# Sparse graph attention on one Trainium2 core: rows with many neighbours in ten lists of 64 instead of four of 128, mixed on TensorE

## The chip, the core and the metric

The kernel runs on one core of one Trainium2 chip. The time is the device time of one execution in microseconds (us), the median of the runs. Engines are named as in the profile: PE is TensorE (PEld its weight loads), DVE is VectorE, ACT is ScalarE, POOL is GpSimd, SP is SyncE.

## What is computed

One graph attention layer over 8192 nodes with 128 features, with a layer norm ahead of it. The adjacency is a dense 8192 x 8192 matrix of int32 (256 MB) in which one entry in 2048 is set, so a row has about four neighbours.

```python
h = jnp.maximum(_layernorm(x, axis=-1), 0.0)
s_i, s_j = h @ attn[:128], h @ attn[128:]
e = leaky_relu(s_i + s_j.T, negative_slope=0.2)
e = e + jnp.where(adj > 0, 0.0, -1e9)
out = x + softmax(e, axis=1) @ h
```

## The kernel before

**Tiles and pairs.** Row 64 q + t lies on partition q in tile t; 64 tiles make 32 pairs. SP loads each tile's part of the adjacency as two halves of 2 MB into a ring of five (`load_pair`, L417); a slot is loaded again when ACT has read it. ACT turns a half into one-byte signs and counts them (`sign_tile`, L623), PE packs the signs of eight chunks of 1024 columns into one word per column offset (`pack_tile`, L1460), and DVE takes the eight greatest words of each quarter (`max_tile`, L780) and from them up to eight neighbours of each row (`find_pair`, ends with the ids at L832). The rows of h with their scores lie in a table in HBM (`h_table`, 132 floats a row). POOL gathers a pair's neighbours with twelve indirect DMAs (`gather_pair`, L527): four slots of each row's own and four that the two rows of a partition share. Two pairs later DVE scores them (`score_pair`, from L991), ACT takes the exponential, and DVE adds them up (`weigh_mix`, `add_row`, L1034 to L1042). Of the last three pairs PE does the sum, with diagonals that ACT writes (`mix_pair`, L1500). SP stores the rows.

**Lists.** A row for which the slots don't suffice is flagged (`flag_pair`) and gets a place in a list: PE counts the flags (`rank_pair`), DVE makes one-hot columns (`key_pair`), and PE adds the row's candidate words into the PSUM tile `listing` at its place (`list_pair`, L1486). A list covers eight pairs and has 128 places, one on each partition, with DEEP = 16 slots. When it closes, `find_deep` (L1064 to L1097) finds the ids, POOL gathers a slot of all places with each indirect DMA into `near_m` (`gather_m`, L538) and the rows of x (L543), `score_deep` (L1102 to L1113) and `exp_m` on ACT make the weights, `add_deep` (L1119 to L1139) adds up sixteen products on DVE, and POOL scatters the rows to the output (`store_m`, L552). For the lists that close at pairs 8, 16 and 24, POOL takes four gathers behind the gathers of each of four pairs, and DVE scores and mixes six pairs after the closing. The fourth list's sixteen gathers follow pair 31's, and DVE mixes it at the very end.

**Rows without neighbours** (the lonely rows) get a dense softmax: DVE makes their scores (`lone_part`, L1224 to L1232), PE sums (`lone_matmuls`, L1537), for early rows in pairs 26 to 30, for late ones at the end. A loop for rows that fit nowhere (the far loop, L1597 and on) passes once even with no such row.

**What sets the order.** Every engine runs its program in the order in which it is written, and waits on semaphores. DVE's loop over the pairs is the one to follow; of pair p it does:

```python
max_tile(2 * p)
if m >= 0 and p % SEG == DEEP_MIX: score_deep(m)
for g in mixes: score_pair(g)            # g = p - 2
if m >= 0 and p % SEG == DEEP_MIX: add_deep(m)
max_tile(2 * p + 1)
key_pair(p - 1); find_pair(p)
weigh_mix(g); add_row(g, 0); flag_pair(p)
if m >= 0 and p % SEG == 0: find_deep(m)
add_row(g, 1)
```

POOL takes `gather_pair(p)` when the ids of pair p stand, and the list's gathers behind it.

Of the kernel before, what the change touches and what calls it, by code (L numbers as in the profile page):

```python
# [5 lines left out]
def graph_attention_kernel(nc: bass.Bass, x: bass.AP, adj: bass.AP, attn: bass.AP, out: bass.AP):  # L6
# [6 lines left out]
    P = 128  # L13
# [39 lines left out]
    SEG = 8  # L53
    SEGS = PAIRS // SEG
    DEEP = 16
# [4 lines left out]
    DEEP_PARTS = (4, 4, 4, 4)  # L60
    DEEP_MIX = 6
# [39 lines left out]
    with ctx:  # L101
# [15 lines left out]
        mixed_m = sb("mixed_m", [P, 2, D], fp32)  # L117
# [16 lines left out]
        ident = sb("ident", [P, P], fp32)  # L134
        entry = sb("entry", [P, P], fp32)
# [43 lines left out]
        best_m = sb("best_m", [P, DEEP], fp32)  # L179
        unused_m = sb("unused_m", [P, DEEP], fp32)  # L180
# [14 lines left out]
        total_m = sb("total_m", [P, 1], fp32)  # L195
        inv_m = sb("inv_m", [P, 1], fp32)
        weight_nm = sb("weight_nm", [P, DEEP], fp32)
# [86 lines left out]
        place_at = rank[:, 256:258]  # L284
        lone_total = rank[:, TILES:TILES + 8]
# [8 lines left out]
        consts = sem("consts")  # L294
        near_zeroed = sem("near_zeroed")
# [45 lines left out]
        scoring_m = sem("scoring_m")  # L341
        below_m_ready = sem("below_m_ready")
        weight_m_ready = sem("weight_m_ready")
        mixing_m = sem("mixing_m")
# [47 lines left out]
        SCORE_M = 4  # L392
        MIX_M = 19
# [12 lines left out]
        def _(sp):  # L406
# [31 lines left out]
            with sp.Fori(0, tiles) as t:  # L438
                with sp.Fori(0, parts) as c:
# [8 lines left out]
                    sp.dma_start(far_x, x_t[:, ds(t, 1), :].rearrange("p o d -> p (o d)")).then_inc(far_x_in, 16)  # L448

        @block.gpsimd  # L450
        def _(pool):
# [5 lines left out]
            nc.gpsimd.memset(ident[:, :], 0.0)  # L457
            nc.gpsimd.memset(place_w[:, :], UNIT).then_inc(consts, 1)
# [16 lines left out]
            nc.gpsimd.memset(near[:, :, :, :], 0.0).then_inc(near_zeroed, 1)  # L475
            for c in range(CHUNKS):
                nc.gpsimd.memset(code_mask[:, c:c + 1], 2 ** SHIFTS[c] * WORDS + WORDS - 1)
# [3 lines left out]
            nc.gpsimd.iota(entry[:, :], pattern=[[1, P]], base=-int(FAR), channel_multiplier=0,  # L481
# [9 lines left out]
            pool.wait_ge(near_zeroed, 2)  # L491
            nc.gpsimd.memset(fill[:, 0:1], float(WORDS // 2))
# [39 lines left out]
            def gather_m(m, slots):  # L532
# [9 lines left out]
                if slots[-1] == DEEP - 1:  # L542
                    pool.indirect_dma_start(  # L543
                        out=x_m[:, :], out_offset=None, in_=x,
                        in_offset=bass.IndirectOffsetOnAxis(ap=row_m[:, m % 2:m % 2 + 1], axis=0),
                        bounds_check=last_row, oob_is_err=False).then_inc(x_m_in, 16)

            def store_m(m):
                pool.wait_ge(mixed_m_ready, m + 1)
                for e in range(2):  # L550
                    pool.wait_ge(stored[e], 16 * (m + 1) * SEG // 2)
# [1093 lines left out]
```

## Time and profile before

| | us |
|---|---|
| median of 3 runs (814.96 to 816.96) | 816.77 |
| the profiled execution | 814.28 |
| its span, from the first to the last instruction | 812.5 |
| DVE busy in the span | 617.1 |
| ACT busy | 534.3 |
| POOL busy | 505.1 |
| PE busy | 376.8 |

The profile is of one execution. A row of a timeline has the start in us from the span's start, the busy time in us, the engine, the line, the operation and its tiles (out<-in), their shapes, how many instructions are merged (x), and in brackets the idle time of the engine ahead of it and what ended it.

### The profile page before, as it was taken

How to read it: one execution, taken by the hardware profiler on the slowest of the kernel's cores; microseconds unless marked ns; L12 is line 12 of the kernel's file. 1: busy time of each engine (PE TensorE's matmuls, PEld its weight loads, DVE VectorE, ACT ScalarE, POOL GpSimd, SP SyncE). 2: the span in 40 equal slices, each digit the busy share in tenths (PEclk: the TensorE clock that was granted, in tenths of full speed). 3: DMA queues.
4: the chain of work that ended last, by engine and by line, in shares of the span. 5: the costliest groups of instructions: out<-in, count | busy, mean ns of one | idle time of the engine just before them, and what ended most of it. 6: DMA issues, size and time to landing. Idle time of an engine off the chain costs nothing.

```text
span 812.5 us, 6431 instructions
## 1 busy us (share of the span) xinstructions
PE 376.8 (46%) x1378; PEld 169.3 (21%) x1378; DVE 617.1 (76%) x2041; ACT 534.3 (66%) x411; POOL 505.1 (62%) x526
## 2 busy tenths in 40 slices
PE   1545334344343444434443444434444544656764
PEld 1322111111110111111110111111111212434753
DVE  6898188777768667698759666698769799899843
ACT  4985676766766666676676666676675767767430
POOL 6720777755556777755547677655547767765772
PEclk9876665555555555555555555555555555876787
DMA  8999999999999999999999999999999999993120
GB/s 336 399 409 418 389 406 409 408 412 409 402 411 412 407 409 409 404 407 407 413 405 407 407 408 409 407 413 412 414 412 410 408 409 409 408 409 126 41 53 6
DMA packets 39719, 301.59 MB, mean 371 GB/s; under 512 B 10682, under 2 KB 17149, under 8 KB 22272
## 3 DMA queue, kind: packets, MB, share of 16 engines
q1 hardware_dynamic: 24032, 277.04, 84.0%
q0 software_dynamic: 15360, 23.88, 8.5%
q10 hardware_dynamic: 288, 0.26, 0.1%
q8 instruction: 11, 0.18, 0.1%
q14 instruction: 28, 0.23, 0.1%
HBM read 303.76 MB, written 8.98 MB: 385 GB/s over the span
## 4 chain that ended last, share of the span: by engine, by line
DMA 76%; issue 10%; ACT 5%; PE 4%; DVE 3%; POOL 0%; DVEq 0%; ACTq 0%
DMA adj_ring<-in_adj_dram 75%; ACT sign_ring L623 4%; PE words L1537 2%; ACT h_all L635 2%; PE words L1500 1%; DVE one_hot L735 1%; DMA x_all<-in_x_dram 1%; PE words L1460 0%; PE words L1496 0%; DVE cand L780 0%; PE words L1614 0%; PE listing L1486 0%; POOL out_dram L568 0%; PE words L1518 0%; ACT terms L630 0%
## 5 line engine op out<-in xcount | busy, mean ns | idle before, releaser
L623 ACT ACTIVATE sign_ring<-adj_ring,half_neg 128x4096 fp8e3<-128x4096 int32 x128 | 474.9, 3711 | 219.3 <-DMA adj_ring<-in_adj_dram 215.4
L527 POOL DMA_INDIRECT near<-h_table,near_id x384 | 391.7, 1020 | 230.6 <-issue 123.2
L1460 PE MATMUL words<-sign_ring,pack_w 128*128 128x512 bf16 x512 | 224.1, 589 | 355.8 <-ACT sign_ring L623 355.8
L780 DVE MAX8 cand<-words 128x8 f32<-128x256 f32 x256 | 91.0, 418 | 112.8 <-PE words L1460 112.5
L1460 PEld LDWEIGHTS words<-sign_ring,pack_w 128*128 128x128 bf16 x512 | 54.6, 126 | 522.1 <-ACT sign_ring L623 452.7
L1039 DVE TENSOR_REDUCE sums<-terms 128x128 f32<-128x1024 f32 x58 | 112.1, 1933 | 2.0
L538 POOL DMA_INDIRECT near_m<-h_table,id_m x64 | 64.7, 1012 | 19.5 <-issue 19.2
L1034 DVE TENSOR_TENSOR terms<-near,weight 128x512 f32<-128x512 f32 (+1 forms) x87 | 73.4, 871 | 0.0
L1451 PE MATMUL words<-place,place_w 128*128 128x512 bf16 x128 | 61.6, 582 | 3.6 <-DVE key L946 3.6
L1486 PEld LDWEIGHTS listing<-cand,one_hot 128*128 128x128 f32 x128 | 33.0, 317 | 10.8 <-issue 7.5
L1441 PE MATMUL listing<-h_all 128*1 128x128 f32 x128 | 19.3, 324 | 22.7 <-ACT h_all L635 22.7
L1486 PE MATMUL listing<-cand,one_hot 128*128 128x34 f32 x128 | 27.6, 358 | 0.2 <-DVE one_hot L950 0.2
L1537 PE MATMUL rank<-h_all,x_all 128*64 128x129 f32 x128 | 21.7, 351 | 4.6 <-DVE key L946 4.6
L623 ACT ACTIVATION_READ_ACCUMULATOR sign_ring<-adj_ring,half_neg 128x1 f32 x128 | 23.8, 186 | 0.0
L797 DVE TENSOR_TENSOR terms<-cand_i,code_mask 128x512 int32<-128x512 int32 x31 | 21.5, 693 | 1.1
L1537 PEld LDWEIGHTS rank<-h_all,x_all 128*64 128x64 f32 x128 | 21.0, 186 | 4.9 <-DVE key L946 4.9
L1042 DVE SCALAR_TENSOR_TENSOR x_all<-sums,inv,x_all 128x128 f32<-128x128 f32 x58 | 20.4, 352 | 2.1
L766 DVE TENSOR_TENSOR near<-h_all,terms 128x2048 f32<-128x2048 f32 x8 | 21.4, 2681 | 0.0
L991 DVE TENSOR_SCALAR score<-near,h_all 128x8 f32<-128x8 f32 x32 | 6.9, 217 | 17.9 <-DMA near<-h_table,near_id 17.9
L501 POOL TENSOR_SCALAR h_all<-x_all,terms 128x128 f32<-128x128 f32 x16 | 13.0, 823 | 11.6 <-DVE terms L752 11.6
L635 ACT ACTIVATE h_all<-x_all,terms 128x128 f32<-128x128 f32 x48 | 18.8, 479 | 2.1 <-DVE terms L752 2.1
L1441 PEld LDWEIGHTS listing<-h_all 128*1 128x1 f32 x128 | 12.4, 99 | 30.0 <-issue 17.2
(293 smaller groups left out, 525.3 us busy)
## 6 DMA issues: line engine op xcount, KB each, us to landing
adj_ring<-in_adj_dram SPq DMA_DIRECT2D x128, 2048.0 KB, 24.6
near<-h_table,near_id POOLq DMA_INDIRECT x384, 6.4
h_table<-h_all POOLq DMA_DIRECT2D x4, 1056.0 KB, 14.9
x_all<-in_x_dram SPq DMA_DIRECT2D x4, 1024.0 KB, 9.3
out_dram<-x_all SPq DMA_DIRECT2D x30, 128.0 KB, 23.9
near_m<-h_table,id_m POOLq DMA_INDIRECT x64
out_dram<-x_all ACTq DMA_DIRECT2D x2, 128.0 KB, 2.4
adj_ring<-h_table SPq DMA_DIRECT2D x1, 132.0 KB
```

The source lines that it names most:

```text
L527: pool.indirect_dma_start(out=near[:, p % RING, k, :], out_offset=None, in_=table, in_offset=bass.IndirectOffsetOnAxis(ap=near_id[:, p % I ...
L538: pool.indirect_dma_start(out=near_m[:, k, :], out_offset=None, in_=table, in_offset=bass.IndirectOffsetOnAxis(ap=id_m[:, k:k + 1], axis=0 ...
L623: nc.scalar.activation(bytes_of, adj_ring[:, n % HALVES, :].rearrange("p (d r i) -> p d r i", r=2, i=WORDS), ACT.Sign, bias=half_neg[:, :] ...
L635: nc.scalar.activation(h_all[:, t, 0:D], x_all[:, t, :], ACT.Relu, bias=shift[:, t:t + 1], scale=rstd[:, t:t + 1]).then_inc(h_ready, 1)
L780: last = nc.vector.max(out=cand[:, p % 2, t % 2, 8 * q:8 * q + 8], in_=words[t % 3][:, q * PART:(q + 1) * PART])
L1034: nc.vector.tensor_tensor(terms[:, at, :], near[:, e, slots, 0:D], weight[:, g % 2, weights].unsqueeze(2).broadcast_to([P, at.stop - at.st ...
L1039: nc.vector.tensor_reduce(sums[:, a, :], terms[:, :, :].rearrange("p k d -> p d k"), AX.X, ALU.add).then_inc(mixing, 1)
L1441: last = nc.tensor.matmul(listing[0:1, 0:D], h_all[:, t, ONE:ONE + 1], h_all[:, t, 0:D], start=(t == 0), stop=(t == TILES - 1))
L1451: nc.tensor.matmul(at[:, k * BANK:(k + 1) * BANK], place_w[:, :], place[:, k * BANK:(k + 1) * BANK], start=True, stop=False)
L1460: last = nc.tensor.matmul(at[:, k * BANK:(k + 1) * BANK], pack_w[:, d, :], twins[:, o + k * BANK:o + (k + 1) * BANK], start=False, stop=(d ...
L1486: last = nc.tensor.matmul(listing[:, 0:REC], one_hot[:, p % 2, a, :], cand[:, p % 2, a, :], start=(p % SEG == 0 and a == 0), stop=(p % SEG ...
L1537: last = nc.tensor.matmul(lone_sum[b], part[:, k * e:(k + 1) * e], h_all[:, c * lt + k, 0:ONE + 1], start=(first and k == 0), stop=(final ...
```

## The change

There are now ten lists, that close after pairs 2, 5, 8, 11, 14, 18, 21, 25, 28 and 32. Each has 64 places (PLACES); a row sits on partitions r and 64 + r, with eight slots (DEEP) on each: the eight greatest codes on the lower one, the next eight on the upper one. So a list takes eight gathers, four behind the gathers of the pair after its last one and four behind those of the next pair. The two partitions of a row exchange their greatest score by a product on PE with a part of the identity (`swap_deep`), DVE lowers by the greater (`lower_deep`), and after ACT's exponential DVE spreads the weights into eight matrices of 128 x 64 with a folded identity (`spread_deep`). PE multiplies them with the gathered rows, which mixes, folds the two halves and sums the weights in one accumulation (`mix_deep`); DVE divides and adds x (`end_deep`). The score stands two pairs after the closing, the mix three. The last list is scored, spread and mixed on PE ahead of the far loop, between and behind the two rows of pair 31. The waits for the last scatters move from POOL to SP.

The core of the diff:

```diff
-    SEG = 8
-    SEGS = PAIRS // SEG
-    DEEP = 16
+    ENDS = (2, 5, 8, 11, 14, 18, 21, 25, 28, 32)
+    STARTS = (0,) + ENDS[:-1]
+    SEGS = len(ENDS)
+    FOUND = {ENDS[m]: m for m in range(SEGS - 1)}
+    PLACES = P // 2
+    DEEP = 8
-    DEEP_PARTS = (4, 4, 4, 4)
-    DEEP_MIX = 6
+    DEEP_PARTS = {0: range(0, 4), 1: range(4, 8)}
...
         @block.sync
...
+            sp.wait_ge(stored_m, 16 * SEGS)
+            sp.wait_ge(lone_stored[0], 16)
+            sp.wait_ge(lone_stored[LAST], 16)
...
         @block.gpsimd
...
             for p in range(PAIRS):
-                if p >= SEG and p % SEG == DEEP_MIX:
-                    store_m(p // SEG - 1)
+                if p < PAIRS - 1 and p - 3 in FOUND:
+                    store_m(FOUND[p - 3])
                 if p < PAIRS - 1:
                     gather_pair(p)
...
-                m = p // SEG - 1
-                if m >= 0 and p % SEG < len(DEEP_PARTS):
-                    at = sum(DEEP_PARTS[:p % SEG])
-                    gather_m(m, range(at, at + DEEP_PARTS[p % SEG]))
+                for late, slots in DEEP_PARTS.items():
+                    if p - late in FOUND:
+                        gather_m(FOUND[p - late], slots)
             gather_m(SEGS - 1, range(0, DEEP))
+            store_m(SEGS - 2)
             load_lone(LAST)
...
         @block.scalar
...
                 sign_tile(2 * p, (0,))
                 exp_step(p - 1)
+                if p - 3 in FOUND:
+                    exp_m(FOUND[p - 3])
                 sign_tile(2 * p, (1,))
                 sign_tile(2 * p + 1, (0,))
-                if p >= SEG and p % SEG == DEEP_MIX:
-                    exp_m(p // SEG - 1)
...
         @block.vector
...
+            def lower_deep(m):
+                dve.wait_ge(swapped_m, m + 1)
+                nc.vector.tensor_tensor(peak_m[:, :], top_m[:, :], other_m, ALU.max).then_inc(peak_m_ready, 1)
+                dve.wait_ge(peak_m_ready, m + 1)
+                nc.vector.tensor_scalar(below_m[:, :], leaky_m[:, :], peak_m[:, 0:1], None, ALU.subtract) \
+                    .then_inc(below_m_ready, 1)
+            def spread_deep(m):
+                dve.wait_ge(weight_m_ready, m + 1)
+                dve.wait_ge(consts_m, 2)
+                form = [P, DEEP, PLACES]
+                nc.vector.tensor_tensor(spread_m[:, :, :], fold[:, :].unsqueeze(1).broadcast_to(form),
+                                        weight_m[:, :].unsqueeze(2).broadcast_to(form), ALU.mult) \
+                    .then_inc(spread_m_ready, 1)
+            def end_deep(m):
+                dve.wait_ge(summed_m, m + 1)
+                nc.vector.reciprocal(inv_m[0:PLACES, :], sum_m[:, ONE:ONE + 1]).then_inc(inv_m_ready, 1)
...
+                nc.vector.scalar_tensor_tensor(mixed_m[:, :], sum_m[:, 0:D], inv_m[0:PLACES, 0:1], x_m[0:PLACES, :],
+                                               ALU.mult, ALU.add).then_inc(mixed_m_ready, 1)
...
                 if p == PAIRS - 1:
                     weigh_pair(BODY)
+                    end_deep(SEGS - 2)
                 max_tile(2 * p)
...
-                if m >= 0 and p % SEG == DEEP_MIX:
-                    score_deep(m)
+                if p - 2 in FOUND:
+                    score_deep(FOUND[p - 2])
                 for g in mixes:
                     if g < BODY:
                         score_pair(g)
-                if m >= 0 and p % SEG == DEEP_MIX:
-                    add_deep(m)
+                if p < PAIRS - 1 and p - 3 in FOUND:
+                    end_deep(FOUND[p - 3])
                 max_tile(2 * p + 1)
                 if 1 < p < PAIRS - 1:
+                    dve.wait_ge(ranked, p)
+                    if p - 2 in FOUND:
+                        lower_deep(FOUND[p - 2])
                     key_pair(p - 1)
...
-                if m >= 0 and p % SEG == 0:
-                    find_deep(m)
+                if p - 2 in FOUND:
+                    spread_deep(FOUND[p - 2])
+                if p in FOUND:
+                    find_deep(FOUND[p])
...
             weigh_pair(BODY + 2)
+            score_deep(SEGS - 1)
+            lower_deep(SEGS - 1)
+            spread_deep(SEGS - 1)
...
-            score_deep(SEGS - 1)
-            add_deep(SEGS - 1)
+            end_deep(SEGS - 1)
             lone_end(LAST)
...
         @block.tensor
...
+            def swap_deep(m):
+                pe.wait_ge(consts_m, 2)
+                pe.wait_ge(top_m_ready, m + 1)
+                nc.tensor.matmul(other_m[0:PLACES, :], ident[:, PLACES:P], top_m[:, :], start=True, stop=True)
+                nc.tensor.matmul(other_m[PLACES:P, :], ident[:, 0:PLACES], top_m[:, :], start=True, stop=True) \
+                    .then_inc(swapped_m, 1)
+            def mix_deep(m):
+                pe.wait_ge(spread_m_ready, m + 1)
+                pe.wait_ge(near_m_in, 16 * DEEP * (m + 1))
+                for k in range(DEEP):
+                    last = nc.tensor.matmul(sum_m, spread_m[:, k, :], near_m[:, k, 0:ONE + 1],
+                                            start=(k == 0), stop=(k == DEEP - 1))
+                last.then_inc(summed_m, 1)
...
                 pack_tile(2 * p)
                 if p > 2:
                     list_pair(p - 2)
+                if p - 3 in FOUND:
+                    wait_rank_bank(p - 1)
+                    mix_deep(FOUND[p - 3])
                 if p == PAIRS - 1:
                     rank_pair(p - 1)
                 pack_tile(2 * p + 1)
+                if p - 2 in FOUND:
+                    wait_rank_bank(p - 1)
+                    swap_deep(FOUND[p - 2])
...
             lone_matmuls(LAST, 0)
-            mix_pair(BODY + 2)
+            mix_pair(BODY + 2, (0,))
+            pe.wait_ge(sizes_ready, 1)
+            swap_deep(SEGS - 1)
+            mix_pair(BODY + 2, (1,))
+            mix_deep(SEGS - 1)
             pe.wait_ge(pair_mixed, PAIRS)
```

The wait at the head of `score_deep` is for all DEEP gathers of the list, before and after: `dve.wait_ge(near_m_in, 16 * DEEP * (m + 1))`. The gathers and scatters of list rows of x now name 64 partitions. The folded identity `fold` is written by POOL among the constants.

## Rows read from the trace of the kernel before

**Rows 1.** The page: span, and shares of the chain that ended last

```profile
span 812.5 us, 6431 instructions
...
DMA 76%; issue 10%; ACT 5%; PE 4%; DVE 3%; POOL 0%; DVEq 0%; ACTq 0%
```

**Rows 2.** Waits of the whole run: us in total, times, longest us

```profile
DVE cand L780 <- PE words L1460: 112.5, 27, 7.3
```

**Rows 3.** Timeline of DVE, end of pair 9 and first part of pair 10

```profile
259.01 0.17 DVE L832 TENSOR_TENSOR near_id<-offset,unused 128x12 int32<-128x12 f32 x1
...
267.66 1.42 DVE L780 MAX8 cand<-words 128x8 f32<-128x256 f32 x4
...
270.15 0.17 DVE L1007 TENSOR_TENSOR below<-leaky,top 128x16 f32<-128x16 f32 x1
276.59 1.43 DVE L780 MAX8 cand<-words 128x8 f32<-128x256 f32 x4 [6.27 <-PE words L1460]
...
281.73 0.17 DVE L832 TENSOR_TENSOR near_id<-offset,unused 128x12 int32<-128x12 f32 x1
```

**Rows 4.** Timeline of DVE, the ids of pair 5 and of pair 30

```profile
169.00 0.17 DVE L832 TENSOR_TENSOR near_id<-offset,unused 128x12 int32<-128x12 f32 x1
...
737.00 0.17 DVE L832 TENSOR_TENSOR near_id<-offset,unused 128x12 int32<-128x12 f32 x1
```

**Rows 5.** Timeline of POOL, start of pair 3's gathers, then pair 9 and its list gathers

```profile
130.74 1.00 POOL L527 DMA_INDIRECT near<-h_table,near_id  x1 [0.31 <-issue]
...
259.45 1.00 POOL L527 DMA_INDIRECT near<-h_table,near_id  x1 [2.22 <-DVE near_id L832]
...
275.67 1.00 POOL L538 DMA_INDIRECT near_m<-h_table,id_m  x1 [0.30 <-issue]
...
279.57 1.00 POOL L538 DMA_INDIRECT near_m<-h_table,id_m  x1 [0.30 <-issue]
```

**Rows 6.** The page's DMA issues: number, median us from issue to landing

```profile
near<-h_table,near_id POOLq DMA_INDIRECT x384, 6.4
```

**Rows 7.** DMA issues from 730 to 813 us, same columns

```profile
near<-h_table,near_id POOLq DMA_INDIRECT x24, 2.6
```

**Rows 8.** Timeline of DVE, score of list 2 (pair 30), search of list 3

```profile
723.75 0.36 DVE L1102 TENSOR_SCALAR score_m<-near_m,si_m 128x16 f32<-128x16 f32 x1
...
724.56 0.17 DVE L1111 TENSOR_REDUCE top_m<-leaky_m 128x1 f32<-128x16 f32 x1
...
764.90 0.18 DVE L1064 CAST cand_m<-listing 128x32 int32<-128x32 f32 x1
...
768.01 0.17 DVE L1097 TENSOR_TENSOR id_m<-offset_m,absent_m 128x16 int32<-128x16 f32 x1
```

**Rows 9.** Groups by line and form: busy us, mean ns | idle before

```profile
L1034 DVE TENSOR_TENSOR terms<-near,weight 128x512 f32<-128x512 f32 x58 | 37.3, 685 | 0.0
```

**Rows 10.** Timeline of DVE, lonely rows in pairs 28 and 31, last tile's maxima

```profile
679.41 1.22 DVE L1224 TENSOR_TENSOR x_all<-x_all,h_all 128x1024 f32<-128x1024 f32 x1
...
746.97 0.28 DVE L1243 TENSOR_TENSOR x_all<-x_all,rank 64x129 f32<-64x129 f32 x1
...
753.55 1.43 DVE L780 MAX8 cand<-words 128x8 f32<-128x256 f32 x4 [0.89 <-PE words L1460]
```

**Rows 11.** Timeline of PE, sums of lonely rows, pair 31's second row

```profile
733.43 6.50 PE L1537 MATMUL rank<-h_all,x_all 128*64 128x129 f32 x32 [1.54 <-DVE key L946]
...
772.70 7.21 PE L1537 MATMUL words<-h_all,adj_ring 128*16 128x129 f32 x64
...
782.17 1.95 PE L1500 MATMUL words<-near,adj_ring 128*128 128x128 f32 x16
```

**Rows 12.** Timeline of POOL, the last list's first gather, the last scatter

```profile
768.94 0.99 POOL L538 DMA_INDIRECT near_m<-h_table,id_m  x1 [0.30 <-issue]
...
803.53 0.98 POOL L568 DMA_INDIRECT out_dram<-adj_ring  x1 [0.32 <-DVE adj_ring L1256]
```

**Rows 13.** Stretch 742 to 748: us, busy us by engine, PEclk, DMA share, GB/s

```profile
742.00:748.00 6.00, 1.32 (x10) 0.91 (x9) 5.58 (x17) 4.14 (x4) 4.48 (x6) 0.83 0.15 41
```

More of the change, by code:

```diff
@@ L457, in _ @@
             nc.gpsimd.memset(ident[:, :], 0.0)
+            nc.gpsimd.memset(fold[:, :], 0.0)
             nc.gpsimd.memset(place_w[:, :], UNIT).then_inc(consts, 1)
@@ L475, in _ @@
             nc.gpsimd.memset(near[:, :, :, :], 0.0).then_inc(near_zeroed, 1)
+            for at in (-PLACES, 0):
+                nc.gpsimd.affine_select(out=fold[:, :], in_=fold[:, :], compare_op=ALU.not_equal, fill=1.0,
+                                        base=at, pattern=[[-1, PLACES]],
+                                        channel_multiplier=1).then_inc(consts_m, 1)
+                pool.wait_ge(consts_m, 1 if at < 0 else 2)
             for c in range(CHUNKS):
@@ L480, in _ @@
             nc.gpsimd.memset(fresh[:, :], 0.0)
-            nc.gpsimd.iota(entry[:, :], pattern=[[1, P]], base=-int(FAR), channel_multiplier=0,
+            nc.gpsimd.iota(entry[:, :], pattern=[[0, 2], [1, PLACES]], base=-int(FAR), channel_multiplier=0,
                            allow_small_or_imprecise_dtypes=True)
@@ L491, in _ @@
             pool.wait_ge(near_zeroed, 2)
+            nc.gpsimd.memset(near_m[:, :, ONE:ONE + 1], 1.0)
             nc.gpsimd.memset(fill[:, 0:1], float(WORDS // 2))
@@ L1060, in find_deep @@
                 f = FIND_M * m
-                dve.wait_ge(listed, SEG * m + SEG)
+                dve.wait_ge(listed, ENDS[m])
                 if m > 1:
@@ L1081, in find_deep @@
                 dve.wait_ge(find_m, f + 7)
-                nc.vector.max(out=best_m[:, 8:16], in_=rest_m[:, :]).then_inc(find_m, 1)
+                nc.vector.max(out=best_m[PLACES:P, :], in_=rest_m[PLACES:P, :]).then_inc(find_m, 1)
                 dve.wait_ge(find_m, f + 8)
@@ L1124, in add_deep @@
+            def end_deep(m):
+                dve.wait_ge(summed_m, m + 1)
+                nc.vector.reciprocal(inv_m[0:PLACES, :], sum_m[:, ONE:ONE + 1]).then_inc(inv_m_ready, 1)
+                dve.wait_ge(inv_m_ready, m + 1)
+                dve.wait_ge(x_m_in, 16 * m + 16)
                 if m > 0:
                     dve.wait_ge(stored_m, 16 * m)
-                for k in range(DEEP):
-                    acc = mixed_m[:, k % 2, :]
-                    if k < 2:
-                        ins = nc.vector.tensor_scalar(acc, near_m[:, k, 0:D], weight_nm[:, k:k + 1], None, ALU.mult)
-                    else:
-                        dve.wait_ge(mixing_m, s + 1 + k)
-                        ins = nc.vector.scalar_tensor_tensor(
-                            acc, near_m[:, k, 0:D], weight_nm[:, k:k + 1], acc, ALU.mult, ALU.add)
-                    ins.then_inc(mixing_m, 1)
@@ L1482, in list_pair @@
                 pe.wait_ge(hot_ready, 2 * p + 2)
-                if p % SEG == 0 and p > 0:
-                    pe.wait_ge(find_m, FIND_M * (p // SEG))
+                if p in FOUND:
+                    pe.wait_ge(find_m, FIND_M * (FOUND[p] + 1))
                 for a in range(2):
                     last = nc.tensor.matmul(listing[:, 0:REC], one_hot[:, p % 2, a, :], cand[:, p % 2, a, :],
-                                            start=(p % SEG == 0 and a == 0), stop=(p % SEG == SEG - 1 and a == 1))
+                                            start=(p in STARTS and a == 0), stop=(p + 1 in ENDS and a == 1))
                 last.then_inc(listed, 1)
+            def swap_deep(m):
[11 more added lines that the diff above has]
+                last.then_inc(summed_m, 1)
             def mix_pair(g, rows=(0, 1)):
```

70 lines of the change are left out of this document (31 added, 39 removed).

## The prediction

> **What bounds the kernel now.** I read the page first. The execution that it shows took 814.28 us, 0.3% under the median of 816.77; its span is 812.5 us, and what lies around the span is 1.8 us. Three quarters of the chain that ended last are the adjacency's DMAs [rows 1]: the matrix streams in, half a tile at a time, and everything else follows it. The waits of the whole run say how closely: VectorE (DVE) waited 112.5 us in 27 pairs for PE's words of a tile, so some 4 us a pair [rows 2]. That is DVE's whole reserve in a pair, and the number on which this prediction turns.
>
> The timeline of DVE shows one pair after another. In pair 9 the ids of the twelve gathers are written at 259.01 to 259.18. DVE then mixes an older pair, takes the maxima of pair 10's first tile at 267.66, scores, and is through at 270.32. The words of the second tile come 6.3 us later; from the start of its maxima (276.59) to the end of the next ids (281.90) is 5.3 us [rows 3]. So DVE needs 11.1 us (259.18 to 270.32) and 5.3 us, 16.4 in all, of a pair period that is 22.7 us: the ids of pair 5 and pair 30 start at 169.00 and 737.00, 25 pairs apart [rows 4].
>
> POOL is the other engine to watch. It issues pair 9's twelve gathers from 259.45 on, and after them, from 275.67 to 279.57, four gathers of a list, 1.30 us each [rows 5]. A gather lands 6.4 us after its issue while the stream runs [rows 6], and 2.6 us after it once the stream is over [rows 7]. The kernel before asks for a list's rows no sooner than six pairs after the list closes, so nobody waits for this.
>
> **The change part by part.** Of a list that closes with pair F-1 (F is an entry of ENDS), POOL now issues gathers 0 to 3 behind pair F's twelve, gathers 4 to 7 behind pair F+1's twelve, and DVE's score of the list stands in pair F+2, ahead of the older pair's score, the second tile's maxima and the next ids. DVE is in order, so all of that, and POOL's next twelve gathers, queue behind this one wait.
>
> The wait in numbers: from the end of pair F+1's ids POOL needs 12 gathers and 3 more steps to issue the last of the list, 19.5 us, and 6.4 for its landing: 25.9. The trace shows the same for its own first list: ids at 259.18, last of the four at 279.57, landing near 286.0 [rows 3, 5]. DVE asks after 11.1 - 1.3 = 9.8 us. **It stands still for 16 us, once a list, with a reserve of 6.3 us a pair.**
>
> Does it recover before the next list? I add up one cycle from list to list with DVE already late, so that no tile is missing:
> - Pair F, from its ids on: POOL issues the store of the list before, 12 gathers and 4 of the list: 17 x 1.30 + 0.3 = 22.4 us. DVE beside it needs 11.1, the list's search 3.3 (764.90 to 768.18 [rows 8]) and 5.3 = 19.7, so POOL binds.
> - Pair F+1: 25.9 to the landing of the last list gather.
> - Pair F+2: score of the list 1.0 (723.75 to 724.73 [rows 8]), of the pair 1.3, lowering by the peak 0.4 (two such small instructions), maxima to ids 5.3: 8.0.
> - Pair F+3, the next F where a list has three pairs: 11.1, the spread 0.7 (one product of 128x512 [rows 9]), the list's end 0.5 (a reciprocal and one product), 5.3: 17.6.
>
> That is 73.9 us where the stream needs 3 x 22.7 = 68.2: DVE and POOL fall back 5.7 us with each list of three pairs. One of four pairs has 16.4 more, 90.3 against 90.9, and gives 0.6 back. **DVE and POOL waiting on each other take the stream's place as the bound.**
>
> The first list: POOL is through with pair 2 at 130.74 [rows 5]. Four list gathers bring it to 135.9, pair 3's twelve to 151.5, the last list gather issues at 155.4 and lands at 161.8; 8.0 later, at 169.8, pair 4's ids stand, and 17.6 after them, at 187.4, pair 5's: 18.2 us after the 169.2 of before [rows 4]. From F = 5 to 14 are three cycles (+17.1), to 18 one of four pairs (-0.6), to 21 +5.7, to 25 -0.6, to 28 +5.7: 45.5 late. The rows without neighbours add work to DVE in pairs 24 to 28, now hidden in the reserve: four parts of three instructions of 1.2 us and smaller ones [rows 10]. POOL's time covers about half of it; one part (3.7), and 2.5 of the rest, lies in the open: +6, 51.5 late at pair 28. Pairs 28 and 29 of the last such list end with pair 30's ids: 22.4 + 1 + 25.9 + 8.0 = 57.3 in place of 45.4, 63.4 late: 737.17 + 63.4 = 800.6.
>
> From there to the maxima of the last tile: 9.8 us to the early rows' sum (737.17 to 746.97 [rows 4, 10]) with the spread 0.7, the sum 0.3, PE's mix of the list in 16 passes at 0.20 (32 passes in 6.50 us at 733.43 [rows 11]) 3.2, its end 0.5, maxima 1.4, key and search of row a 2.7: 18.6, so 819.2, where before the last tile's maxima start at 753.55 [rows 10]: **+65.7 us**.
>
> The end after that: POOL starts the last list at 768.94 [rows 12], some 0.5 later in these terms, and its eighth gather issues at 778.5 and lands between 781.1 and 784.9. Score 1.0, swap on PE 0.4, pair 31's second row 2.2 (782.17 [rows 11] and its start), the mix in 16 passes at 0.11 (64 passes in 7.21 us [rows 11]) 1.8: 786.5 to 790.3, where before PE is free at 784.12. I take the middle, +4. PE sets the end there (its lone matmuls release the last store, 803.53 [rows 12]), so DVE's 3.75 us of additions and POOL's eight gathers that go away return nothing. The last waits move from POOL to SP: POOL's last issue ends at 804.51, 8.0 us ahead of the span's end, and its wait for the landing (2.6 us from the issue [rows 7], so 1.6 from its end) may come to lie beside what POOL does to finish; between 0 and 1.6, I take 1. Together +3.
>
> What costs nothing: the constants on POOL lie ahead of its long wait for the first rows; ACT's exponential of the list holds back signs in pair F+3, but DVE needs 11 us to get there and the half tile (3.7 us) and its words (1.9) fit; the 28 DMAs more on POOL are in the cycle above where they count. If ACT's or PE's cover were gone, some 1 us a list would come on top, 9 us: the upper end. **Sum: 814.3 + 65.7 + 3 = 883 us.**
>
> **One price from both sides.** The landing decides: 6.4 us beside the stream, 2.6 without it [rows 6, 7]. The stream would still need 68.2 of 73.9 us, so its DMAs are in flight nearly always, and I take 6.4. With 2.6 the first ids of pair 5 stand at 183.6 (14.4 late), the cycle has 70.1 us (+1.9, and -4.4 for four pairs), pair 28 is 13.2 + 6 late and pair 30 26 to 27; with 2.3 to the last tile and 3 at the end that is 846. The Trainium skill's page "DMA: Bandwidth & Descriptors", in the section "Anatomy of one DMA — SWDGE (gpsimd) path", puts a DMA that POOL issues at a fixed 2.0 us plus bytes at 436 GB/s, so about 2.2 us for 128 rows of 528 bytes; by it the sum would be near 843 us. The trace agrees with it only after the stream (2.6), and beside the stream shows nearly three times as much.
>
> **Rivals.** (1) The stream runs dry so often that list gathers land in 2.6 us: 846, as above. The rule of the Trainium skill's page "DMA: Bandwidth & Descriptors" (same section) comes to this one. Against it: 92% of the cycle is needed for the stream. Chance 0.12. (2) The wait is covered after all, because the second four gathers come earlier than I read the order; the stream stays the bound and the end's +3 remains, with up to 4 us for POOL's DMAs in the stream: about 819. Rows 5 speak against it. Chance 0.06. (3) Faster: from 742 to 748 ACT still waits for the stream while the DMA share is 0.15 [rows 13], so very few of the sixteen engines trail and set its end. The folded lists put most fetched rows on the lower 64 partitions. If the trailing engine serves upper ones, it sheds list rows: at most 48 gathers of 8 rows of 528 bytes at a sixteenth of 369 GB/s (a pair's 8.4 MB in 22.7 us), 9 us, half of that likely. It decides only if the 16 us wait is covered and the end's +4 is too: 814.3 - 4 - 1 = 809. Chance 0.03. (4) The change doesn't hold its rows: a list over 64 sends rows to the far loop, hundreds of us. Counted from the reference's adjacency the fullest list has 56; under 0.01.
>
> **Numbers.** My forecast has 0.78. A difference under 0.3% (2.5 us) can't be told from none here. Slower: the forecast, rival 1, most of rival 2: 0.94; within: 0.03; faster: 0.03. The range leaves out rivals 2 and 3 and reaches from the short landing, 845, to the sum with the uncovered 1 us a list and landings of 7 us, 900; the forecast's own is 862 to 900.
>
> **What the profile after would show.** Right: DVE waits some 16 us for near_m at the list's score, nine times; ids from F+1 to F+2 are 34 us apart; the DMA share falls under 1 in the middle; ACT no longer waits mainly for the stream. Wrong: ids stay 22.7 us apart, or those waits are short because POOL is further ahead than its rows say; a cycle near 70 us would show the short landing.

## The result, and the profile after

The changed kernel takes 874.55 us, median of 8 runs (872.95 to 875.23), the kernel before 815.56 (813.12 to 816.96): a ratio of 1.0721, 95% interval 1.0706 to 1.0737. The prediction was 883, with a range of 845 to 900. The profiled execution took 877.41 us, its span is 873.7, which is 61.2 more than the span before [rows 1].

The page of the changed kernel: its span, the chain that ended last, and two of its DMA issues (count, median us from issue to landing).

```profile
span 873.7 us, 7042 instructions
...
DVE 30%; POOL 26%; issue 19%; DMA 11%; PE 9%; ACT 3%; POOLq 0%; DVEq 0%; ACTq 0%
...
near<-h_table,near_id POOLq DMA_INDIRECT x384, 6.7
...
near_m<-h_table,id_m POOLq DMA_INDIRECT x80, 6.4
```

DMA had 76% of the chain before and has 11% now. Gathers still land in 6.4 us and more, as beside the stream before [rows 6], not in 2.6 [rows 7]. The waits of the whole run (us in total, times, longest) show what took DMA's place:

```profile
ACT weight L657 <- DVE below L1023: 236.1, 32, 20.1
...
DVE score_m L1118 <- DMA near_m<-h_table,id_m: 155.6, 10, 21.5
...
DVE cand L796 <- PE words L1479: 3.6, 4, 2.0
```

DVE's reserve, 112.5 us in which it waited for words of a tile [rows 2], is down to 3.6, and 155.6 us of waiting for list rows stand in its place. The last list has 6.5 of them, the nine in the stream 149.1, 16.6 each. ACT stands behind DVE: its exponentials, which its program has between the signs, wait 236.1 us for DVE's scores (10.9 in the kernel before), and while ACT waits it frees no slot of the ring. So a wait on DVE comes to stop the loads. Windows of two stretches (the last three columns are PEclk, DMA share, GB/s):

```profile
300.00:400.00 100.00, 39.72 (x152) 19.81 (x152) 71.97 (x251) 62.44 (x40) 58.11 (x59) 0.61 0.92 366
400.00:500.00 100.00, 40.83 (x140) 16.85 (x138) 77.96 (x273) 68.02 (x42) 65.06 (x66) 0.61 0.95 383
```

In the kernel before the DMA share was 1.01 in both of these stretches, at 408 GB/s; now 6 to 10% less is moved. One cycle, timeline of DVE from the ids of pair 8 (an F) to those of pair 11 (the next F):

```profile
258.77 0.17 DVE L848 TENSOR_TENSOR near_id<-offset,unused 128x12 int32<-128x12 f32 x1
...
278.46 0.17 DVE L848 TENSOR_TENSOR near_id<-offset,unused 128x12 int32<-128x12 f32 x1
...
306.37 0.23 DVE L1118 TENSOR_SCALAR score_m<-near_m,si_m 128x8 f32<-128x8 f32 x1 [17.85 <-DMA near_m<-h_table,id_m]
...
313.78 0.17 DVE L848 TENSOR_TENSOR near_id<-offset,unused 128x12 int32<-128x12 f32 x1
...
331.35 0.17 DVE L848 TENSOR_TENSOR near_id<-offset,unused 128x12 int32<-128x12 f32 x1
```

POOL beside it: the store of the list before, pair 8's first gather, the first of pair 9's, the last list gather, and pair 10's first:

```profile
257.29 0.93 POOL L572 DMA_INDIRECT out_dram<-mixed_m,row_m  x1 [0.30 <-issue]
259.21 1.01 POOL L547 DMA_INDIRECT near<-h_table,near_id  x1 [0.99 <-DVE near_id L848]
...
280.21 0.99 POOL L547 DMA_INDIRECT near<-h_table,near_id  x1 [0.30 <-issue]
...
299.74 1.00 POOL L558 DMA_INDIRECT near_m<-h_table,id_m  x1 [0.30 <-issue]
...
314.22 1.01 POOL L547 DMA_INDIRECT near<-h_table,near_id  x1 [12.23 <-DVE near_id L848]
```

The wait on both sides is to be seen: DVE stands 17.85 us for the gather that POOL issued at 299.74, then POOL stands 12.23 us for the ids that DVE could not write meanwhile. The cycle is 72.6 us, where the stream needs 68.2.

### The profile page after: what moved, and what is told of

Same layout as the page of the kernel before. It is cut to its first block, busy times and chain, and to the rows that moved or that the text cites. A ratio compares the mean times of both kernels' runs of the same rounds, so it can differ in the third digit from the quotient of the medians.

```text
span 873.7 us, 7042 instructions
## 1 busy us (share of the span) xinstructions
PE 367.2 (42%) x1578; PEld 196.0 (22%) x1578; DVE 628.3 (72%) x2121; ACT 528.1 (60%) x413; POOL 526.8 (60%) x558
## 4 chain that ended last, share of the span: by engine, by line
DVE 30%; POOL 26%; issue 19%; DMA 11%; PE 9%; ACT 3%; POOLq 0%; DVEq 0%; ACTq 0%
POOL near L547 19%; POOL near_m L558 7%; DMA near_m<-h_table,id_m 5%; DVE sums L1055 5%; DVE terms L1050 3%; PE words L1479 3%; DVE cand L796 3%; DVE near L782 2%; DMA out_dram<-mixed_m,row_m 2%; PE rank L1525 2%; ACT sign_ring L640 2%; DMA h_table<-sums 2%; PE rank L1576 1%; DVE one_hot L751 1%; PE words L1539 1%
## 5 line engine op out<-in xcount | busy, mean ns | idle before, releaser
L640 ACT ACTIVATE sign_ring<-adj_ring,half_neg 128x4096 fp8e3<-128x4096 int32 x128 | 473.3, 3699 | 46.4 <-DMA adj_ring<-in_adj_dram 45.7
L1479 PE MATMUL words<-sign_ring,pack_w 128*128 128x512 bf16 x512 | 188.5, 514 | 191.6 <-ACT sign_ring L640 191.6
L657 ACT ACTIVATE weight<-below 128x16 f32<-128x16 f32 x32 | 6.9, 216 | 236.1 <-DVE below L1023 236.1
L1479 PEld LDWEIGHTS words<-sign_ring,pack_w 128*128 128x128 bf16 x512 | 54.4, 119 | 319.0 <-ACT sign_ring L640 248.3
L1118 DVE TENSOR_SCALAR score_m<-near_m,si_m 128x8 f32<-128x8 f32 x10 | 2.4, 242 | 155.6 <-DMA near_m<-h_table,id_m 155.6
L558 POOL DMA_INDIRECT near_m<-h_table,id_m x80 | 80.6, 1008 | 24.4 <-issue 24.1
L1517 PE MATMUL rank<-top_m,ident 128*64 128x1 f32 x20 | 3.4, 237 | 180.1 <-DVE top_m L1127 180.1
L1050 DVE TENSOR_TENSOR terms<-near,weight 128x512 f32<-128x512 f32 (+1 forms) x87 | 73.9, 877 | 0.0
L1470 PE MATMUL words<-place,place_w 128*128 128x512 bf16 x128 | 53.5, 512 | 2.3 <-DVE key L962 2.3
L1525 PE MATMUL rank<-near_m,spread_m 128*64 128x129 f32 x160 | 34.7, 406 | 29.6 <-issue 21.2
L1525 PEld LDWEIGHTS rank<-near_m,spread_m 128*64 128x64 f32 x160 | 31.4, 217 | 30.7 <-issue 30.5
L1510 PEld LDWEIGHTS listing<-cand,one_hot 128*128 128x128 f32 x128 | 28.5, 275 | 8.9 <-issue 5.2
L1460 PE MATMUL listing<-h_all 128*1 128x128 f32 x128 | 19.5, 326 | 22.7 <-ACT h_all L652 22.7
L1576 PE MATMUL rank<-h_all,x_all 128*64 128x129 f32 x128 | 22.4, 358 | 7.1 <-DVE key L962 7.1
L1510 PE MATMUL listing<-cand,one_hot 128*128 128x34 f32 x128 | 24.1, 324 | 0.2 <-DVE one_hot L966 0.2
L813 DVE TENSOR_TENSOR terms<-cand_i,code_mask 128x512 int32<-128x512 int32 x31 | 21.5, 694 | 1.1
```

What stands on the lines that cost most here:

```text
L558: pool.indirect_dma_start(out=near_m[:, k, :], out_offset=None, in_=table, in_offset=bass.IndirectOffsetOnAxis(ap=id_m[:, k:k + 1], axis=0 ...
L640: nc.scalar.activation(bytes_of, adj_ring[:, n % HALVES, :].rearrange("p (d r i) -> p d r i", r=2, i=WORDS), ACT.Sign, bias=half_neg[:, :] ...
L813: nc.vector.tensor_tensor(codes[:, :, :, :].rearrange("p a w c -> p (a w) c"), cand_i[:, :, :].rearrange("p a w -> p (a w)").unsqueeze(2). ...
L1050: nc.vector.tensor_tensor(terms[:, at, :], near[:, e, slots, 0:D], weight[:, g % 2, weights].unsqueeze(2).broadcast_to([P, at.stop - at.st ...
L1470: nc.tensor.matmul(at[:, k * BANK:(k + 1) * BANK], place_w[:, :], place[:, k * BANK:(k + 1) * BANK], start=True, stop=False)
L1479: last = nc.tensor.matmul(at[:, k * BANK:(k + 1) * BANK], pack_w[:, d, :], twins[:, o + k * BANK:o + (k + 1) * BANK], start=False, stop=(d ...
```

## The experiments

Each run is compared with runs of the kernel before on the same chip, and "+15.1" is the difference of the two medians. The changed kernel's own is +59.0. Times inside a trace are held against the one trace of the kernel before; in experiment 4 the pairs ahead of its first wait already stand some 1.6 us earlier than there, so a difference of 1 to 2 us between two traces says little.

**1. All eight gathers ahead of the next pair's.**

```diff
-    DEEP_PARTS = {0: range(0, 4), 1: range(4, 8)}
+    DEEP_PARTS = {0: range(0, 8)}
```

> The changed kernel with one line different: all eight gathers of a list behind the twelve of pair F, none behind pair F+1's. Theory (DVE's wait for the last four list gathers is the whole loss in the stream): from the ids of pair F POOL needs 1.3 + 19 x 1.3 + 0.3 = 26.3 us to the issue of the eighth gather, which lands 6.4 later, at 32.7; DVE asks 22.7 + 9.8 = 32.5 us after those ids, so it waits 0 to 2 us a list in place of 16, the ids stay 22.7 us apart, and only the end's 3.5 us remain: 818 us (812 to 826). Rival (what costs is the work itself: 80 list gathers, the spread, PE's lone passes, list rows in the DMA queues): nothing changes but an order, 865 to 876.

Measured: 826.34 (+15.1; ratio 1.0177, 1.0157 to 1.0198). Its waits:

```profile
DVE cand L796 <- PE words L1479: 75.2, 20, 6.5
DVE score_m L1118 <- DMA near_m<-h_table,id_m: 19.4, 4, 7.5
...
ACT sign_ring L640 <- DMA adj_ring<-in_adj_dram: 206.2, 110, 3.6
```

The time is just over the theory's range. The list waits are gone but for four (the first two lists' 5.8 and 7.5 us, where 0 to 2 was expected, one of 0.6, and the last list's 5.6), DVE waits for words again, and ACT waits for the stream 110 times (24 times, 45.7 us, in the changed kernel). So 44 of the 59 us are the place of four gathers on POOL. The other 15 are more than the 3.5 that the theory left. In spans it is 13.9: the stream's last half tile lands 3.3 later (751.0, before 747.7); DVE starts the last tile's maxima at 762.40, 8.9 later than before [rows 10], so 5.6 more behind the stream; and from there to the end 64.0 us in place of 59.0.

**2. The same end with PE's idle time filled** (and 1.'s line):

```diff
             mix_pair(BODY + 2, (0,))
+            lone_matmuls(LAST, 1, range(10))
             pe.wait_ge(sizes_ready, 1)
...
-            lone_matmuls(LAST, 1)
+            lone_matmuls(LAST, 1, range(10, TILES // 2))
```

> As the first kernel of this call, and at the end PE does ten of the last 32 lonely matmuls (20 of 64 passes) ahead of the last list's swap, where it stands still for 3.1 us in the changed kernel. Theory (at the end PE's late swap moves the far loop and with it the last lonely matmuls by 3.7 us): 2.8 us less than the first kernel of this call, about 815 (810 to 823). Rival (the end is set by POOL's last scatters and their landings): no difference to the first kernel of this call beyond 1 us.

Measured: 822.84 (+11.6; 1.0124 to 1.0166), 3.5 below experiment 1 ("the first kernel" of the text), on the side of the theory: the two intervals overlap, but all four runs lie below all four of experiment 1, on the same chip. In the traces, from the start of the last maxima to the end of the span are 59.5 us (761.16 to 820.7) in place of 64.0. What keeps it 11.6 us above the kernel before wasn't parted further.

**3. Eight lists, further apart, gathers as in the changed kernel.**

```diff
-    ENDS = (2, 5, 8, 11, 14, 18, 21, 25, 28, 32)
+    ENDS = (2, 5, 9, 14, 19, 24, 28, 32)
```

> The changed kernel with eight lists that close after pairs 2, 5, 9, 14, 19, 24, 28 and 32, their gathers placed as in the changed kernel, so that each still makes DVE wait 16 us. Theory (a wait is paid back by 6.3 us of reserve a pair as long as the next list is four or more pairs away): 17 us late at pair 5 as now, about 0.6 given back to pair 9, 7 with each list of five pairs, so about 2 late at pair 19 and none at 24; the lonely rows and the last list in the stream bring 6 + 14, the end 3.5: 838 us (828 to 850). Rival (each list costs its 6.4 us, 57.5 over nine): seven lists in the stream cost 45 + 3.5, 862 (855 to 868).

Measured: 854.28 (+43.0; 1.0498 to 1.0540), between the two. The trace parts it. Windows of the middle:

```profile
400.00:500.00 100.00, 42.02 (x131) 16.70 (x132) 73.49 (x250) 67.71 (x42) 58.80 (x60) 0.57 1.01 410
500.00:600.00 100.00, 43.26 (x137) 17.41 (x135) 74.44 (x250) 67.30 (x40) 64.98 (x66) 0.57 1.01 410
```

The stream doesn't stop there. The ids are 7.3 us later than before at pair 14, 8.4 at 19 and 8.3 at 24, although DVE waits 16 us for a list in each of these stretches: three waits, no loss. The 8 us come from the first two lists, three pairs apart, and the rest from the last two: pair 26 is 20.9 late, the last tile 36.4. Two things in the theory were wrong: the 8 us of the first two lists are not given back (none was to be left at pair 24), and it counted on reserve in pairs 24 to 30, which the lonely rows use.

**4. The kernel before, made to wait.**

```diff
-    DEEP_MIX = 6
+    DEEP_MIX = 4
```

> The kernel before with the score, mix and store of its three lists in the stream in the fourth pair behind the closing, not the sixth, so right behind the pair that takes the last four gathers. Theory: DVE waits 16 to 17 us at each of the three scores (0 before), the buffers between the stream and DVE hold what comes meanwhile, the eight pairs to the next list give back 6.3 us each, and the time stays within 1%: 812 to 823. Rival (such a wait goes into the time less one pair's reserve): 3 x 10 us, 845 (838 to 855).

Measured: 825.95 (+14.7; 1.0158 to 1.0213), over the theory's band. DVE's ids of pairs 11 to 15, with the score:

```profile
303.78 0.17 DVE L832 TENSOR_TENSOR near_id<-offset,unused 128x12 int32<-128x12 f32 x1
...
329.94 0.23 DVE L1102 TENSOR_SCALAR score_m<-near_m,si_m 128x16 f32<-128x16 f32 x1 [16.07 <-DMA near_m<-h_table,id_m]
...
342.39 0.17 DVE L832 TENSOR_TENSOR near_id<-offset,unused 128x12 int32<-128x12 f32 x1
...
358.94 0.17 DVE L832 TENSOR_TENSOR near_id<-offset,unused 128x12 int32<-128x12 f32 x1
...
375.44 0.17 DVE L832 TENSOR_TENSOR near_id<-offset,unused 128x12 int32<-128x12 f32 x1
...
394.85 0.17 DVE L832 TENSOR_TENSOR near_id<-offset,unused 128x12 int32<-128x12 f32 x1
```

Without the wait these ids stand at 305.40, 327.41, 349.53, 373.32 and 395.4. Here they are 15 us late at pair 12, 9 at 13, 2 at 14 and level at 15. After the second wait it is the same. The third (12.6 us) stands in pair 28, and the last tile's maxima start at 760.81, 7.3 late. The span is 10.8 longer; of the other 3.5 us, 2.6 lie behind POOL's last issue (11.6 to the end of the span, before 9.0), and their cause isn't known. So a wait of 16 us is free in the middle of this kernel and not near its end.

**5 to 7. One list at a time.** From experiment 1, single lists get the late half back:

```diff
+    SPLIT = (4,)
...
-                for late, slots in DEEP_PARTS.items():
-                    if p - late in FOUND:
-                        gather_m(FOUND[p - late], slots)
+                for f, m in FOUND.items():
+                    parts = DEEP_PARTS if m in SPLIT else {0: range(0, DEEP)}
+                    if p - f in parts:
+                        gather_m(m, parts[p - f])
```

with SPLIT of (4,), then (8,), then (0, 1).

> All eight gathers of a list behind pair F's twelve, as in the first experiment (826.3 us), but for the one list that closes after pair 14: its second four stand behind the next pair's twelve again, as in the changed kernel. Theory: DVE waits 16 to 20 us once, at pair 16, pays it back by the reserve of the next three pairs while loads that are in flight go on, and nothing is left at the end: 826 us (824 to 829). Rival (each list's wait has a fixed price, a ninth of the 48 us between the changed kernel and the first experiment): 831.7 (830 to 834).

> The same with the list that closes after pair 28 in place of 14. Theory: the wait at pair 30 stands three tiles ahead of the end of the stream, where nothing is left to pay it back with; the eight lists before it cost nothing more than in the first experiment: DVE's last tile comes 8 to 12 us later, 836 us (833 to 840). Rival (fixed price of each): 831.7 (830 to 834).

> The same with the two lists that close after pairs 2 and 5. Theory: the second wait comes three pairs after the first, before that one is paid back, so the loads stop; in the run with eight lists the stream's last half tile landed at 756.3 after these same two waits, in the first experiment at 751.0, so 5.3 us are lost for good: 831.5 (829 to 835). Rival (fixed price of each): 837 (835 to 840).

Measured, on one chip: 827.33 (+12.4; 1.0114 to 1.0184) with list 14 alone, 842.57 (+27.6; 1.0299 to 1.0364) with 28 alone, 835.57 (+20.6; 1.0203 to 1.0266) with 2 and 5. Each interval is some 3 us to either side. The first costs nothing that shows; taken as the level, 28 costs 15.2, more than the theory's 8 to 12, and the pair 2 and 5 costs 8.2. A fixed price of 5.4 each fits neither list 14 nor list 28; the run with 2 and 5 alone would fit it (835.57 lies in the rival's range and 0.6 above the theory's). DVE with list 14, then with list 28:

```profile
425.82 0.23 DVE L1120 TENSOR_SCALAR score_m<-near_m,si_m 128x8 f32<-128x8 f32 x1 [16.27 <-DMA near_m<-h_table,id_m]
...
433.22 0.17 DVE L850 TENSOR_TENSOR near_id<-offset,unused 128x12 int32<-128x12 f32 x1
...
467.44 0.17 DVE L850 TENSOR_TENSOR near_id<-offset,unused 128x12 int32<-128x12 f32 x1
```

```profile
750.78 0.23 DVE L1120 TENSOR_SCALAR score_m<-near_m,si_m 128x8 f32<-128x8 f32 x1 [15.61 <-DMA near_m<-h_table,id_m]
...
758.19 0.17 DVE L850 TENSOR_TENSOR near_id<-offset,unused 128x12 int32<-128x12 f32 x1
```

Both waits are 16 us. Beside the run with list 28 as level, pair 16's ids (433.2) are 9.6 late and pair 18's (467.4) no longer; beside the run with list 14, pair 30's (758.2) are 14.4 late and the last tile's maxima (777.8) 14.8. With lists 2 and 5 the stream's last half tile lands at 761.9, 9.0 later than with list 14: the loads had stopped, and that is not made good. Only these two were tried as a pair, at the start of the stream, and the first of them waits 21.5 us; whether two such lists cost 8 further on isn't shown.

**8. DVE's score moved behind the ids, gathers left late.**

```diff
                     find_pair(p)
+                    if p - 2 in FOUND and p < LATER:
+                        score_deep(FOUND[p - 2])
...
                 if p < PAIRS - 1:
                     rank_pair(p - 1)
+                    if p - 2 in FOUND and p < LATER:
+                        pe.wait_ge(keyed, p)
+                        swap_deep(FOUND[p - 2])
```

(LATER = 24; the same calls at their old places only from pair 24 on, the lowering behind the flags.)

> The changed kernel with its gathers where they are, but for the seven lists that close up to pair 21 DVE's score stands behind pair F+2's ids, not ahead of its second maxima, and the exchange and the lowering behind that; the lists of pairs 25 and 28 stay as they are. Theory (it is DVE's order that costs, because maxima, ids and so POOL's next gathers queue behind the wait): DVE asks 22.7 us after pair F+1's ids in place of 9.8, the rows land 25.9 after them, it waits 3 to 4 us within a reserve of 6.3, and these seven lists cost nothing in the stream; the two late ones keep theirs, 15 for pair 28's by the run that has only that one, and about 11 for pair 25's: 826 + 15 + 11 = 852 us (845 to 858). Rival (the placement of the gathers on POOL costs by itself, whatever DVE does ahead of the wait): 870 to 876.

Measured: 863.97 (+51.2; 1.0618 to 1.0659): outside both. The cycle from pair 5 to 8 on DVE, and PE's exchange in it:

```profile
183.97 0.17 DVE L849 TENSOR_TENSOR near_id<-offset,unused 128x12 int32<-128x12 f32 x1
...
231.46 0.27 DVE L1119 TENSOR_SCALAR score_m<-near_m,si_m 128x8 f32<-128x8 f32 x1 [10.94 <-DMA near_m<-h_table,id_m]
...
244.38 1.43 DVE L797 MAX8 cand<-words 128x8 f32<-128x256 f32 x4 [2.17 <-PE listing L1515]
...
250.15 1.43 DVE L797 MAX8 cand<-words 128x8 f32<-128x256 f32 x4 [2.66 <-PE words L1484]
255.26 0.17 DVE L849 TENSOR_TENSOR near_id<-offset,unused 128x12 int32<-128x12 f32 x1
```

```profile
232.46 0.24 PE L1522 MATMUL rank<-top_m,ident 128*64 128x1 f32 x1 [20.39 <-DVE top_m L1128]
```

It is 71.3 us long, 1.3 less than in the changed kernel. My expectation let DVE ask 22.7 us after the ids of pair F+1, which holds only while it is on time; late, it asks after its own 16.6 and still waits 11. And PE's exchange of the peaks now comes late too: PE stands 20.4 us for it, the next tiles' packing stands behind it on PE, and DVE waits 4.8 us for that. So the edit moved PE's order along with DVE's, and its result doesn't settle the theory: by an estimate from these rows the cycle without the 4.8 us would be 66.5, less than the stream's 68.2. An order that moves DVE's score and spares PE's packing wasn't tried.

**9. Eight lists, gathers early, idle time filled** (1., 2. and 3.'s lines together).

```diff
-    ENDS = (2, 5, 8, 11, 14, 18, 21, 25, 28, 32)
+    ENDS = (2, 5, 9, 14, 19, 24, 28, 32)
...
-    DEEP_PARTS = {0: range(0, 4), 1: range(4, 8)}
+    DEEP_PARTS = {0: range(0, 8)}
...
+            lone_matmuls(LAST, 1, range(10))
```

> All eight gathers of a list behind pair F's twelve, the idle time of PE at the end filled with ten lonely matmuls, and eight lists that close after pairs 2, 5, 9, 14, 19, 24, 28 and 32 in place of ten. Theory (without the waits a list in the middle of the stream is hidden in DVE's reserve, so two fewer save nothing; the stream's trailing engine and the last pairs set the time): as with ten, 822.8 within 2.5 us. Rival (each list costs its work, a ninth of the 12 us that the run with ten stays above the kernel before): 2.5 to 3 us less with two fewer, 820, and still slower than the kernel before.

Measured: 821.94 (+9.2; 1.0092 to 1.0125), the best of the versions with folded lists, and slower than the kernel before. It is 2.4 us nearer to it than experiment 2; the theory allowed 2.5, the rival wanted 2.5 to 3, so this doesn't decide between them. In its trace the span is 7.9 us longer than before: the stream's last half tile lands 2.9 later (750.6), the last tile's maxima start 5.6 later (759.11), and from there it is 2.3 more; what makes these wasn't parted. No version here beats the kernel before.

**10. The kernel before with PE's idle time filled** (2.'s split of the lonely matmuls).

```diff
             mix_pair(BODY + 2)
+            lone_matmuls(LAST, 1, range(10))
             pe.wait_ge(pair_mixed, PAIRS)
```

> The kernel before, with ten of the last 32 lonely matmuls (20 of 64 passes, 2.8 us) moved ahead of the far loop, into the 2.65 us in which PE stands still there. Theory (the far loop keeps its start, and behind it DVE's additions of the last list, which end at 801.94, 0.7 ahead of PE's 802.6, become the bound at once): 0 to 0.7 us faster, within 0.3% of the kernel before. Rival (PE's end alone sets the time): 2.8 us faster.

Measured: 814.43 against 814.94 (ratio 0.9994, 0.9976 to 1.0012). As the theory had it. From the last maxima to the far loop's first pass are 35.5 us in place of 33.2, but 2.2 of these 2.3 are there before the moved passes: the late lonely rows' first sums start 21.3 us after the last maxima (before 19.1), as PE ran slower ahead of them (granted clock 0.57 from 767 to 772 us, mostly the lower level of 1.2 GHz; in the kernel before 1.00, the level of 2.4 GHz). Behind pair 31's second row the far loop keeps its start: 4.7 us after that row's first pass (783.42), before 4.6 (782.17). The end on PE and DVE:

```profile
794.99 6.78 PE L1537 MATMUL words<-h_all,adj_ring 128*16 128x129 f32 x44
```

```profile
802.86 0.29 DVE L1139 TENSOR_TENSOR mixed_m<-mixed_m 128x128 f32<-128x128 f32 x1
803.07 0.15 DVE L1253 RECIPROCAL adj_ring<-words 16x1 f32<-16x1 f32 x1
```

PE is done at 801.8, 27.8 us after the start of those first sums (before 29.9), DVE's additions at 803.15, 29.2 after it as before, and the lonely rows' end now waits for DVE.

**11. The last waits back on POOL, the rest as changed.**

```diff
-            sp.wait_ge(stored_m, 16 * SEGS)
+            pool.wait_ge(stored_m, 16 * SEGS)
```

(and the two below it)

> The changed kernel with the three waits for the last scatters on POOL, as in the kernel before. The prediction's term: SP's waits save 1 us of 0 to 1.6, so 875.5 against 874.5. Rival (POOL's own finish, which ends the span some 8 us after its last issue in both traces, doesn't start earlier for it): no difference, 874.5 within 1 us.

Measured: 876.74, 2.2 above the changed kernel's median, but on another chip, where its ratio is 1.0788 (1.0770 to 1.0807) to a kernel before that ran at 812.76. Times from two chips don't settle 1 us. In the traces POOL's last issue starts at 864.08 and the span ends 10.1 later; with SP's waits it is 864.97 and 8.7. That would be 1.4 for the move, but the same stretch is 9.0 in the kernel before (from 803.53 [rows 12]) and 11.6 in experiment 4, both with POOL's waits, and 8.7 to 10.4 in the experiments with SP's. So the prediction's 1 us is not shown, nor is it refuted.

## Why the prediction was right, and where it was off

- **The wait.** 16 us a list were forecast, 16.6 were measured, for the reason given: POOL's second four gathers behind pair F+1's twelve. Experiment 1 takes that away and 44 of 59 us with it. That the mean fits so well is in part luck: the first wait is 21.5 us, the next six are 17.5 to 18.2, and the last two 8.9 and 12.1. At pair 27 DVE works on lonely rows first (688.51 to 696.07) and asks later; at pair 30 the stream is over and the gather issued at 781.54 has landed by 783.94, after 2.4 us. The row by which the prediction checked its 25.9 (ids at 259.18, landing near 286.0) gives 26.8.
- **The landing, and rival 1.** 6.4 us was taken, 6.4 and 6.7 were measured; 846 would have needed 2.6 (and is 848 by its own terms, as the sum leaves out the last +1.9 before pair 28). From the fixed 2.0 us plus bytes at 436 GB/s that the Trainium skill's page "DMA: Bandwidth & Descriptors", section "Anatomy of one DMA — SWDGE (gpsimd) path", states, 2.2 us is the estimate for such a gather. Beside the stream the trace has nearly three times that, also at a DMA share of 0.92, and the measurement decides.
- **The cycle.** Forecast 73.9 as 22.4 + 25.9 + 8.0 + 17.6; measured 72.6 as 19.7 + 27.9 + 7.4 + 17.6. **The step that missed is the store in pair F's 17 instructions on POOL.** The prediction put the store of the list before behind pair F's ids; POOL issued it ahead of them, at 257.29, and had 16 to issue, 21.1 us in place of 22.4. POOL binds there all the same: pair 9's ids start at 278.46, 19.7 us after pair 8's, and its first gather starts 1.75 us after them, only 0.30 behind POOL's own last instruction. The store makes 1.3 us a cycle; of the rest, the way to the landing is 0.6 longer than summed and pair F+2's part 0.6 shorter. In pairs 25 and 28, where DVE has more to do, it binds (the next pair's first gather starts 0.44 us after its ids).
- **The lateness** was forecast as 18.2, 51.5, 63.4 and 65.7 us at pairs 5, 28, 30 and the last tile; it is 17.1, 43.2, 54.4 and 57.7 (186.12, 734.77, 791.36 and 811.27 in the trace after). Five cycles of three pairs and two of four make 7.3 of the 8 us that are missing. The cycles with four pairs take 89.5 and 90.3 (90.3 forecast).
- **Who binds.** DVE and POOL took the stream's place, but less purely than the text says: of 57.7 us the stream's last half tile is 30.9 late (778.6), and DVE is 26.8 further behind it.
- **The end.** +3 forecast (+4, -1); in the spans it is 62.4 for 59.0, +3.5. The far loop starts 37.0 us after the last maxima in place of 33.2, +3.8; from POOL's last issue on it is 0.3 shorter, which experiment 11 doesn't tie to the waits on SP.

PE at the end of the changed kernel, waiting for the list's scores, and DVE for its last rows, 5.8 us after their issue at 836.26:

```profile
843.14 0.19 PE L1517 MATMUL rank<-top_m,ident 128*64 128x1 f32 x1 [3.13 <-DVE top_m L1127]
...
848.24 0.40 PE L1651 MATMUL words<-ident,adj_ring 128*128 128x128 f32 x2 [0.70 <-issue]
```

```profile
842.06 0.34 DVE L1118 TENSOR_SCALAR score_m<-near_m,si_m 128x8 f32<-128x8 f32 x1 [6.48 <-DMA near_m<-h_table,id_m]
```

That is near the long end of the 2.6 to 6.4 that was given, although the stream was over. The far loop's loads are in flight then (its 128 KB of the adjacency need 5.7 us); whether they hold the gather up wasn't tried.

- **Rivals 2 and 3.** Rival 2 (819) would have needed the gathers ahead of pair F+1's, which is experiment 1: there the end and the last pairs make it +15.1. Rival 3, a trailing DMA engine that sheds rows, is not seen: with no wait in the way (experiment 1) the stream ends 3.3 us later than before.
- **What the prediction left open** is the price of one wait. Its cycle sum told that a list of three pairs loses and one of four doesn't. Experiments 3 to 7 show the rest: next to nothing in the middle with four pairs or more behind it, 8 for the first two, which follow each other in three pairs, 15 at pair 28.

## What to carry to other kernels

Here a wait on an in-order engine was priced by what came after it more than by its length. So compare wait and reserve over the whole distance to the next such wait, and take no reserve where other work (here the lonely rows, the last pairs) has it. Look first at where the producer's instructions stand in its own queue; moving four gathers ahead of twelve others on POOL was worth 44 us, moving the consumer's wait back on DVE 8, as PE's packing then came to stand behind the same wait. Who moves a wait on one engine should look at what else is queued behind it on the others.

## What the runs showed of the hardware that was not expected

A half tile's load is spread over sixteen DMA engines, each of which adds one to its semaphore by the updates in the trace. In the kernel before, the last of the sixteen updates trails the eighth by 2.0 us at the 24th half tile and by 12.1 at the last (735.6 and 747.7): one part falls behind all through the stream (behind the fifteenth by 0.1 us at the 24th, by 8.8 at the last), and it is what ACT waits for. The steady growth speaks for one and the same engine; the updates don't name it. In experiment 4 the three waits let it catch up: the last trails the eighth by 5.0 us at the 49th half tile and by 0.9 at the 57th, behind the first wait, and by 1.8 at the last, which lands at 749.1, only 1.4 later than without the waits. This fits with pauses of 16 us that cost the stream next to nothing. Where little has fallen behind, a pause has less to give back: with the lists of pairs 2 and 5 the last trails the eighth by only 1.8 us at the 17th and 25th half tiles, and at the end the parts land 8 to 12 us later than with list 14, so that being early may be part of those 8 us. The Trainium skill's page "DMA: Bandwidth & Descriptors", section "Why a DMA increments its semaphore by 16 and not by 1", says that the engines finish independently and that only the full count means that all data is there; the trace agrees, with 12.1 us between the eighth part and the last. What makes that part slower stays open.
